# One perceiver layer: three score banks, grouped transposes, joined feed-forward halves

## What was changed

In the loop the scores go round three banks (4, 5, 6) in place of two, so the third score of a row no longer waits for the first two to be read. The turns of the probabilities are made two at a time after two values products, not one after each; the third uses bank 7. In the last section the clearing of a buffer by GpSimd waits until the last probabilities are normalised, and the first output product starts on each quarter of its operand. In the feed-forward the two-pass code comes first behind the branch, the first products of the second half are put ahead of the last down product of the first, and the last two blocks' products ahead of their down products. The tokens of the second half are turned one quarter at a time, in gate banks, within four steps of the first half; in those steps the up product goes ahead of the gate product. The first half's output is stored by ScalarE's queue.

```diff
         Q_BANK = ((4, 5, 6, 7), (6, 7, 2, 3))
-        T_BANK = (5, 6, 5, 6)
+        S_BANK = (4, 5, 6, 4, 5, 6, 4, 5)
+        T_BANK = (5, 6, 7, 6)
         QN_BANK = (4, 7, 4, 7, 6, 7, 6, 7)
         X2_BANK = (0, 1, 4, 7)
-        X3_BANK = ((5, 6, 7, 0), (4, 5, 6, 7))
+        X3_BANK = ((5, 6, 7, 0), (2, 0, 2, 0))
         GATE_BANK = (2, 0)
         UP_BANK = (3, 1)
...
             for i in range(NT):
                 pool.tensor_tensor(xres[:, i, :], xres[:, i, :], ob_bc[:], ALU.add).then_inc(xb_made, 1)
             pool.wait_ge(s_biased, 8 * NPAIR)
+            pool.wait_ge(ptdiag_made, NPAIR)
             for u in range(2):
                 ins = pool.memset(q2bd[:, u], 0.0)
             ins.then_inc(q2bd_zero, 1)
...
                 if n == 0:
                     pe.wait_ge(kt_lo, 4 * p + 4)
                     pe.wait_ge(qbd_made, p + 1)
-                if n == 1 and not first:
-                    pe.wait_ge(pt_made, 4 * p - 1)
-                if not (first and n < 2):
-                    pe.wait_ge(s_biased, 8 * p + n - 1)
-                ins = mm3(bank[4 + n % 2][:, 0:SP_], lambda a: qbd[:, a, b, g, :],
+                if n == 2 and not first:
+                    pe.wait_ge(pt_made, 4 * p)
+                if n >= 3:
+                    pe.wait_ge(s_biased, 8 * p + n - 2)
+                ins = mm3(bank[S_BANK[n]][:, 0:SP_], lambda a: qbd[:, a, b, g, :],
                           lambda c: kT[:, c, g, b, :], True, True)
                 ins.then_inc(s_filled, 1)
 
-            def probs_turn(p, n):
+            def probs_turn(p, n, first=False):
                 b, c = divmod(n, 2)
                 if c == 0:
                     pe.wait_ge(norm_done, 2 * p + b + 1)
-                if n >= 2:
-                    pe.wait_ge(pt_made, 4 * p + n - 1)
+                if n == 2 and not first:
+                    pe.wait_ge(o_moved, p)
+                if n == 3:
+                    pe.wait_ge(pt_made, 4 * p + 2)
                 for g in range(G):
                     ins = pe.transpose(bank[T_BANK[n]][:, g * P:(g + 1) * P], Pn[:, b, g, c * P:(c + 1) * P], ident[:])
                 ins.then_inc(pt_filled, 1)
...
             def attend(p, par, first=False):
 
                 pe.wait_ge(ptdiag_made, p + 1)
+                pe.wait_ge(pt_made, 4 * p + 4)
                 if not first:
                     pe.wait_ge(o_moved, p)
                 pe.matmul(bank[7][:, 2 * G * T:4 * G * T], blockmask[:], ptdiag[:].rearrange("p b g t -> p (b g t)"),
                           start=True, stop=True)
-                pe.wait_ge(pt_made, 4 * p + 4)
                 pe.wait_ge(v_made, 4 * p + 4)
                 for b in range(2):
                     for g in range(G):
...
                 keys(q, 0, 1 - par)
                 if not first:
                     attend(p - 1, 1 - par, second)
+                if first:
+                    pe.wait_ge(q_made, 2 * G)
                 scores(p, 2, first)
                 scores(p, 3, first)
                 keys(q, 1, 1 - par)
...
                 keys(q, 2, 1 - par)
                 scores(p, 7, first)
                 keys(q, 3, 1 - par)
-                if first:
-                    pe.wait_ge(q_made, 2 * G)
-                for i in range(4):
-                    values(q, i, 1 - par)
-                    probs_turn(p, i)
+                for b in range(2):
+                    values(q, 2 * b, 1 - par)
+                    values(q, 2 * b + 1, 1 - par)
+                    probs_turn(p, 2 * b, first)
+                    probs_turn(p, 2 * b + 1, first)
 
             def turn_x(n):
                 half, k = divmod(n, DC)
...
                                            xh[half][:, c, k * P:(k + 1) * P], ident[:])
                     ins.then_inc(x2t_filled, 1)
 
-            pe.wait_ge(o_moved, NPAIR)
             pe.wait_ge(wide_made, 2)
             pe.wait_ge(wo_in, 16)
             for i in range(NT):
...
                 if i >= 2:
                     pe.wait_ge(x1_made, i - 1)
                 for k in range(DC):
+                    if i == 0:
+                        pe.wait_ge(*((o_last, k + 1) if k < DC - 1 else (o_moved, NPAIR)))
                     ins = pe.matmul(bank[2 + i % 2][:], oT2[:, k, i * P:(i + 1) * P], woT[:, k, :],
                                     start=k == 0, stop=k == DC - 1)
                 ins.then_inc(r1_filled, 1)
...
                 if i < NT - 1:
                     project2(i)
 
-            def turn_x3(half):
-                pe.wait_ge(xh_made, 16 + 4 * half + 4)
-                if half == 0:
-                    pe.wait_ge(qn_made, NT)
-                    pe.wait_ge(l2_made, NT)
-                else:
-                    pe.wait_ge(x2_made, NT)
-                    pe.wait_ge(x3_lo, 4)
-                for k in range(DC):
-                    b = bank[X3_BANK[half][k]]
-                    for c in range(4):
-                        ins = pe.transpose(b[:, c * P:(c + 1) * P], xh3[:, 4 * half + c, k * P:(k + 1) * P], ident[:])
-                    ins.then_inc(x3_filled, 1)
+            def turn_x3(half, k):
+                b = bank[X3_BANK[half][k]]
+                for c in range(4):
+                    ins = pe.transpose(b[:, c * P:(c + 1) * P], xh3[:, 4 * half + c, k * P:(k + 1) * P], ident[:])
+                ins.then_inc(x3_filled, 1)
 
             def feed_forward(lhs_w, rhs_w):
                 def gate_up(n, par, half, w, dst, filled):
...
                                   lambda b: xn3T[half][:, b, k, :], k == 0, k == DC - 1, lhs_w)
                     ins.then_inc(filled, 1)
 
-                def down(n, par, first, last):
+                def rows_in(n, par, half, turn=None):
+                    pe.wait_ge(gu_lo, n + 1)
+                    if not (isinstance(n, int) and n < 2):
+                        pe.wait_ge(h_made, n - 1)
+                    if turn is None:
+                        gate_up(n, par, half, 0, bank[GATE_BANK[par]], g_filled)
+                        gate_up(n, par, half, 1, bank[UP_BANK[par]], u_filled)
+                    else:
+
+                        gate_up(n, par, half, 1, bank[UP_BANK[par]], u_filled)
+                        pe.wait_ge(x3_lo, DC + turn + 1)
+                        gate_up(n, par, half, 0, bank[GATE_BANK[par]], g_filled)
+
+                def down(n, par, first=False, last=False):
                     pe.wait_ge(h_lo, n + 1)
                     pe.wait_ge(d_lo, n + 1)
                     for t in range(4):
...
                             ins.then_inc(acc_filled, 1)
                     ins.then_inc(d_done, 1)
 
-                def ffn_step(n, par, half, prev, tokens=False):
-                    pe.wait_ge(gu_lo, n + 1)
-                    if not (isinstance(n, int) and n < 2):
-                        pe.wait_ge(h_made, n - 1)
-                    gate_up(n, par, half, 0, bank[GATE_BANK[par]], g_filled)
-                    if tokens:
-                        turn_x3(1)
-                    gate_up(n, par, half, 1, bank[UP_BANK[par]], u_filled)
-                    if prev:
-                        down(n - 1, 1 - par, False, False)
-
-                for half in range(2):
-                    base_n = half * NJ
-                    ffn_step(base_n, 0, half, False)
-                    ffn_step(base_n + 1, 1, half, False, tokens=half == 0)
-                    if half:
-                        pe.wait_ge(x3_made, 4)
-                    else:
-                        pe.wait_ge(x3_lo, 2 * DC)
-                    down(base_n, 0, True, False)
-                    with pe.Fori(0, (NJ - 2) // 2) as it:
-                        for u in range(2):
-                            ffn_step(2 * it + (base_n + 2 + u), u, half, True)
-                    down(base_n + NJ - 1, 1, False, True)
-
-            turn_x3(0)
+                rows_in(0, 0, 0)
+                rows_in(1, 1, 0)
+                pe.wait_ge(x2_made, NT)
+                for k in range(DC):
+                    if k == 0:
+                        down(0, 0, first=True)
+                        pe.wait_ge(xh_made, 3 * NT)
+                    pe.wait_ge(h_made, k + 1)
+                    turn_x3(1, k)
+                    if k:
+                        down(k, k % 2)
+                    rows_in(2 + k, k % 2, 0, turn=k)
+                down(DC, DC % 2)
+                rows_in(6, 0, 0)
+                down(5, 1)
+                rows_in(7, 1, 0)
+                down(6, 0)
+                with pe.Fori(0, (NJ - 8) // 2) as it:
+                    for u in range(2):
+                        rows_in(2 * it + 8 + u, u, 0)
+                        down(2 * it + 7 + u, 1 - u)
+                rows_in(NJ, 0, 1)
+                down(NJ - 1, 1, last=True)
+                rows_in(NJ + 1, 1, 1)
+                pe.wait_ge(x3_made, 4)
+                down(NJ, 0, first=True)
+                with pe.Fori(0, (NJ - 4) // 2) as it:
+                    for u in range(2):
```

(122 more changed lines are left out.)

## What the kernel has to compute

```python
# x: (32, 32, 512), ctx: (32, 257, 512); 16 heads of 32
def xattn(query, ctx):                 # cross attention
    q, k, v = query @ Wq.T + bq, ctx @ Wk.T + bk, ctx @ Wv.T + bv     # split into heads
    scores = q @ k.T * 32 ** -0.5 + rel_bias
    scores = where(mask, scores, -inf)
    return softmax(scores) @ v @ Wo.T + bo
def attn(x):                           # distance attention of 32 tokens, per head
    q = x @ q_weight
    w = softmax(-(|q_t|^2 + |q_s|^2 - 2 q_t.q_s) / sqrt(32))
    XA = x @ (q_weight @ q_weight.T / sqrt(32))
    return (w @ XA) @ v_weight @ out_w.T + out_b
def ffn(x):                            # integer weights / 127, hidden size 1536
    return (silu(x @ wg.T) * (x @ wu.T)) @ wd.T
x = x + xattn(layernorm(x), ctx)
x = x + attn(layernorm(x))
x = x + ffn(layernorm(x))
```

## Baseline

| what | before |
|---|---|
| median of 3 runs | 779.74 us |
| profiled execution | 779.52 us, span 777.8 us |
| TensorE busy | 752.6 us (97%) |
| VectorE busy | 473.6 us (61%) |
| ScalarE busy | 329.5 us (42%) |
| GpSimd busy | 342.5 us (44%) |
| TensorE of the chain that ended last | 90% |
| norm of one 128x257 tile on VectorE, mean of 128 | 453 ns |

### Profiler output for the unedited kernel

The page is one execution under the profiler, slowest core; times in us unless marked ns, Lnnn a source line. Parts: engine busy times, 40 slices in busy tenths (PEclk is TensorE's granted clock), DMA queues, the critical chain, the costliest instruction groups (busy, mean ns, idle before and its releaser), DMA issues.

```text
span 777.8 us, 15936 instructions
## 1 busy us (share of the span) xinstructions
PE 752.6 (97%) x5897; PEld 594.8 (76%) x5897; DVE 473.6 (61%) x897; ACT 329.5 (42%) x642; POOL 342.5 (44%) x455
## 2 busy tenths in 40 slices
PE   8999999999999999999999999789999979999997
PEld 7788888888888888888888888644765447887885
DVE  5835466466466466466466457747457786666654
ACT  5436235245244244244244333221366655554542
POOL 3655656656656556557557564800296200000000
PEclk9999999999999999999999999999999999999999
DMA  8342111211211211201201122200010023444442
GB/s 322 138 144 78 46 73 59 59 60 57 70 48 57 81 37 57 87 31 57 88 30 57 34 72 122 100 2 0 1 63 21 1 71 121 135 148 136 148 136 107
DMA packets 18099, 61.40 MB, mean 79 GB/s; under 512 B 2192, under 2 KB 4880, under 8 KB 15120
## 3 DMA queue, kind: packets, MB, share of 16 engines
q1 hardware_dynamic: 17488, 59.85, 22.5%
q10 hardware_dynamic: 576, 1.05, 0.4%
HBM read 58.80 MB, written 2.10 MB: 78 GB/s over the span
## 4 chain that ended last, share of the span: by engine, by line
PE 90%; DVE 5%; ACT 2%; DMA 1%; issue 1%; SPq 1%; DVEq 0%; ACTq 0%
PE bank L497 70%; PE bank L709 4%; PE bank L536 4%; PE bank L769 3%; PE bank L553 3%; DMA xres<-in_x_bt 1%; PE bank L757 1%; PE bank L745 1%; DVE Pn L1176 1%; PE bank L741 1%; PE bank L544 1%; PE bank L681 1%; ACT pbd L1000 1%; PE bank L641 0%; PE bank L586 0%
## 5 line engine op out<-in xcount | busy, mean ns | idle before, releaser
L497 PE MATMUL bank<-wvT,ctxT 128*128 128x512 f32 x768 | 189.5, 396 | 0.0
L497 PE MATMUL bank<-ctxT,wkT 128*128 128x512 f32 x768 | 186.1, 392 | 0.3 <-DVE ctxT L1130 0.3
L497 PEld LDWEIGHTS bank<-wvT,ctxT 128*128 128x128 f32 x768 | 140.8, 188 | 27.6
L497 PEld LDWEIGHTS bank<-ctxT,wkT 128*128 128x128 f32 x768 | 140.0, 188 | 27.7 <-issue 0.5
L392 POOL TENSOR_TENSOR ctxT<-ctxs,ctxT 128x2048 fp32r<-128x2048 f32 x15 | 69.1, 4608 | 94.8 <-ACT ctxT L871 94.5
L497 PE MATMUL bank<-xn3T,wT 128*128 128x512 f32 x384 | 92.4, 392 | 4.2 <-issue 4.2
L867 ACT COPY V<-bank 128x512 f32<-128x512 f32 x64 | 37.6, 587 | 138.8 <-PE bank L497 138.5
L1193 DVE COPY PT<-bank 128x512 f32<-128x512 f32 x64 | 43.8, 687 | 78.8 <-PE bank L536 78.8
L497 PEld LDWEIGHTS bank<-xn3T,wT 128*128 128x128 f32 x384 | 72.0, 188 | 21.1 <-issue 5.2
L932 ACT ACTIVATE Pn<-Pn,nmax 128x257 f32<-128x257 f32 x128 | 63.6, 500 | 51.2 <-DVE nmax L1181 51.2
L1176 DVE TENSOR_TENSOR Pn<-bank,biasmask 128x257 f32<-128x257 f32 x128 | 49.8, 420 | 50.6 <-PE bank L497 50.6
(11 more groups left out here) (153 smaller groups left out, 984.9 us busy)
## 6 DMA issues: line engine op xcount, KB each, us to landing
ctxs<-in_ctx SPq DMA_DIRECT2D x15, 1024.0 KB, 4.8
w_int<-in_ffn_w SPq DMA_DIRECT2D x24, 512.0 KB, 3.6
w_scan<-in_ffn_w SPq DMA_DIRECT2D x16, 576.0 KB, 3.7
w_int<-in_ffn_w SPq DMA_DIRECT2D x24, 256.0 KB, 2.6
xres<-in_x_bt SPq DMA_DIRECT2D x2, 1024.0 KB, 12.4
xres<-in_x_tb SPq DMA_DIRECT2D x1, 2048.0 KB, 7.8
out<-xres SPq DMA_DIRECT2D x4, 512.0 KB, 3.0
masku<-in_mask SPq DMA_DIRECT2D x16, 64.2 KB, 4.4
```

Source lines behind the costliest of these rows:

```text
L497: ins = pe.matmul(dst, lhs(a), rhs(b), start=first and n == 0, stop=last and n == len(passes) - 1)
```

## Expected

TensorE, busy 97% of the span, was taken to bound the kernel. Loop 10 us, norm 1, output quarters 0.5, branch 1.5 and feed-forward joins 1 made 14 us: 779.7 to 766 us, between 759 and 771.

## Measured

New time over old: 0.9848, so faster.

The changed kernel takes 768.0 us (767.05 to 769.37, 4 runs) against 779.59 us before: a ratio of 0.9848, 95% interval 0.982 to 0.9875. The profiled execution took 767.3 us, with a span of 765.6 us against 777.8.

What follows compares the result with a forecast made beforehand.

Steps and rivals of the forecast that it cites:

- the third score bank: Loop: three scores in a row take 1.08 us instead of 1.51, so 0.43 us less per iteration.
- The grouped turns: Loop: two fewer transitions between a turn and a product give 0.2 us per iteration.
- the other score pairs: Loop: the score pairs besides the three in a row may give another 0.1 us per iteration.
- the 10 forecast: Loop: about 0.7 us per iteration by 15 iterations, 10 us in all.
- The last section: After the loop: 1 us from an undisturbed norm and about 0.5 us from starting the output product by quarters.
- the norm that GpSimd's clearing disturbs: Last section: the norm of half a pair falls from 2.84 to 1.8 us, so 1 us comes back.
- Starting the output product by quarters: Last section: starting the output product on each quarter of its operand gives about 0.5 us.
- wait at the branch: Feed-forward: with the narrow path first, half of TensorE's 3.06 us before the first product goes, 1.5 us.
- joining the halves of the feed-forward and its last two steps: Feed-forward: joining the halves and the last two steps gives about 1 us.
- The waits for the second half's tokens: Feed-forward: the 1.14 us wait goes, but the first gate product waits about as long; nothing counted.
- The danger named beforehand: Feed-forward: token waits stall four steps by 3 us each, the loop gains only 5: 787 us; slower given 0.03.

Runs made afterwards that it cites:

- the second profile: The changed kernel itself, nothing edited, run again on another chip: 768.63 us, a ratio of 0.9848.

## Afterwards

### Why the prediction was right

The prediction was 766 us, 14 us faster, between 759 and 771; 768.0 us came out, 11.6 us faster, inside the range. Part of that is luck, since misses cancelled: in the first profiles, whose spans differ by 12.2 us, the loop gave 2.6 us less than forecast and the feed-forward almost nothing of 1 us, while the last section and the branch gave more.

- **The main cause is the third score bank.** With three scores in a row and two banks, the third waited until VectorE had read the first: 1.51 us for three scores before, 1.08 after. The kernel before with three banks alone took 773.41 us against 780.41, a ratio of 0.9915 (0.9889 to 0.9942); the changed kernel put back to two banks took 776.6 us, and its loop 6.25 us longer. The forecast of 0.43 us an iteration was met.
- **The grouped turns were mis-sized.** They were to save 0.2 us an iteration, 0.1 for each transition between transposes and products that goes away. The transitions do go, but two turns back to back take 0.79 us where two single ones left the next product 0.35 us each. With the turns one by one again the last pair began 1.49 us later, 0.10 us an iteration. A further 0.1 us for the other score pairs did not come: a pair took 0.82 us before (two starts of the timeline, 324.12 to 324.94) and 0.81 after. So the loop gave 7.44 us, not the 10 forecast (0.7 by 15, which is 10.5).
- **The last section was forecast at 1.5 us and gave 2.8 us in the first profile of the changed kernel, but 0.6 in the second (21.50 and 23.68 us from the first score of the last pair to the first output product, against 24.29 before).** One us was to come from the norm that GpSimd's clearing disturbs. That was read rightly, and undersized: four norm instructions took 2.84 us beside the clearing and 1.14 without, where four at the usual 453 ns, 1.8 us, had been counted. One of the four took 2.06 us, until the clearing was over; the others lost next to nothing. The Trainium skill's "GPSIMD Engine Reference", section Specifications, states that GpSimd shares its SBUF interfaces with VectorE, with contention for VectorE instructions in a 2-port mode or with two SBUF inputs. The trace agrees that one engine holds up the other; whether the norm is such an instruction no run here shows. What was missed is the clock: before, TensorE stood 2.94 us for that norm and then ran 3 us at 1.2 GHz, so the product behind took 5.23 us, not 3.76. With the early clearing alone put back, both returned: the wait grew by 1.70 us and the product by 1.53. Starting the output product by quarters was to give 0.5 us, and the wait before it fell from 1.42 to 0.93 us; no run had this edit alone. In the second profile TensorE stood 1.72 us in the attention product after the loop, for no wait that the profile shows, and its clock then fell; that took most of the gain back. Five of six profiles of the changed kernel and its variants have such a wait, of 1.46 to 1.80 us.
- **The branch gained about 2 us, not 1.5, and the joined feed-forward next to nothing.** Half of the 3.06 us wait at the branch was counted, and 1 us for joining the halves of the feed-forward and its last two steps. In fact 3.26 us went at the branch, and 2.15 us came back at the end, where TensorE now jumps over the three-pass code: two packets of code are loaded beside the last store, which lands 4.4 us after SyncE began to wait for it, not 2.3. With the old order of the branch put back the wait was 3.14 us and the store's wait 2.3 us. The Trainium skill's "Runtime: NRT & Kernel Launch", section Instruction fetch mechanics, states that a taken branch whose target isn't in the loaded window forces a DMA fetch; the runs agree with 3.06 and 3.14 us at the taken branch and none when the code follows. The stretch from the first feed-forward product to the last adds shrank by 0.85 us, but that gain goes with the branch too: before, a second stand of 1.10 us followed the jump. With the old order of the branch put back, the new feed-forward took 136.59 us, against 136.68 and 136.97 in the two profiles of the old one (the kernel before, and with three banks alone), so by these its own share is at most 0.4 us. Net, the old order cost 2.0 us in the traces (3.32 before the first product, 0.76 behind it, less 2.09 at the end).
- **The waits for the second half's tokens stayed small, as forecast.** The wait of 1.14 us before was to be replaced by one about as long; in its place came 0.99 us for weights and 0.45 us for tokens. The danger named beforehand, 3 us at each of four steps, did not come.

### What to carry to other kernels

Count how many products of a kind follow one another before their reader can catch up, and give them that many banks; here one bank more in a loop was worth half of the gain. A short wait of TensorE can cost twice, once as the wait and once as the clock after it, so work on GpSimd that holds up the engine it waits for is worth moving. Turning a branch round moves the jump, and the profile's last microseconds have to be read before the gain is booked. And a shorter stretch is not yet the gain of the edit made in it: here the feed-forward's 0.85 us went with the branch ahead of it.

### What the runs showed of the hardware that was not expected

- The last store lands later where TensorE jumps at the end: in every profile with the jump there, two packets of code are loaded in the last 10 us and the last wait for the store was 3.9 to 4.6 us (five profiles); in the three with the jump at the start no code is loaded there and it was 2.3 us. With the order of the branch alone put back it fell from 4.4 to 2.3 us. How the packets hold up the store is not shown.
- The same stand does not always lower the clock. After waits of 2.94, 3.37 and 3.38 us at one product the clock fell to 0.50 and the product took 5.23, 5.37 and 5.29 us, against 3.76 after 1.68 us. After the stand of 3.06 us at the branch before, the clock stayed at 1.00, and after 3.08 and 3.14 us in two other runs it was 0.50. In the attention product after the loop a stand of 1.72 us was enough once, and after 1.46 us in three profiles it stayed at 1.00.
- VectorE's norm was not slowed throughout by GpSimd's clearing but held up once: one instruction took 2.06 us, in the kernel before and with the early clearing put back, and ended 0.15 us after the clearing in both; the median was 0.35 us.
- A wait of 1.46 to 1.80 us with no releaser in the profile stood in the attention product after the loop in five of six profiles of the changed kernel and its variants, and in neither profile with the old code around it. A load of code is a guess; no run here tested it.
